# An attention layer with a gated recurrence: the order of TensorE's work inside a step

### What does this kernel compute?

```python
mod = (silu(c) @ wmod).reshape(4, 6, 1, -1)          # sa, ca, ga, sb, cb, gb; |ga|, |gb| at least 0.25
h = layernorm(x) * (1 + ca) + sa
Q, K, V = (proj(h, W, b) for W, b in ((Wq, bq), (Wk, bk), (Wv, bv)))    # h @ W.T + b, by heads
probs = softmax(Q @ K.T / sqrt(16))
out = (probs * where(arange(L) == 0, 0.5, 1.0)) @ V
x = x + ga * (out @ Wo.T + bo)
h = layernorm(x) * (1 + cb) + sb
for t in range(4):                                    # one row of the batch after the other
    f, i = sigmoid(h[t] @ wf.T + cell @ uf.T + bf), sigmoid(h[t] @ wi.T + cell @ ui.T + bi)
    cell = f * cell + i * tanh(h[t] @ wc.T + cell @ uc.T + bc)
x = x + gb * tanh(h @ wo.T + cell @ uo.T + bo)
```

### What was edited?

TensorE computes all four `scoresT` tiles of a step at its start, then a pair of `scores` tiles, the value products, the fill if the step has one (other than `maxT`, which stays at the end), and then the other pair of `scores` tiles. ScalarE's list follows: all four exponentials, then the copy of `acc` in the steps that have one.

```diff
--- before.py
+++ after.py
@@ -604,19 +604,20 @@
 
 
                 for i in range(STEPS):
-                    for n in (0, 1):
+                    for n in range(4):
                         exponents(ph, i, n)
                     if maxima_run(ph, i):
                         for n in (0, 1):
                             max_scores(ph, i, n)
                     if prior or i >= LAG:
                         weigh_values(ph, i)
-                    for n in (2, 3):
-                        exponents(ph, i, n)
+                    beside_values = i in ph.at and ph.at[i][0] != "maxT"
+                    if beside_values:
+                        fill(ph, *ph.at[i])
                     if maxima_run(ph, i):
                         for n in (2, 3):
                             max_scores(ph, i, n)
-                    if i in ph.at:
+                    if i in ph.at and not beside_values:
                         fill(ph, *ph.at[i])
 
             pe.wait_ge(consts, 1)
@@ -660,12 +661,11 @@
         def _(act):
             run = nc.scalar.activation
 
-            def exponentials(ph, i, tiles):
+            def exponentials(ph, i):
                 step = STEPS * ph.b + i
 
                 wait_past(act, pv_done, step - LAG)
-                for n in tiles:
-                    h, qh = T_ORDER[n]
+                for n, (h, qh) in enumerate(T_ORDER):
                     m = 4 * i + n
                     act.wait_ge(scoresT_full, 4 * STEPS * ph.b + m + 1)
                     run(probs[:, step % (LAG + 1), h, qh * HALF:(qh + 1) * HALF], scoresT[ph.turn(m)[0]],
@@ -731,10 +731,9 @@
 
             def steps(ph, prior):
                 for i in range(STEPS):
-                    exponentials(ph, i, (0, 1))
+                    exponentials(ph, i)
                     if i % KT == LAG - 1 and (prior or i >= KT):
                         evacuate_output(ph, i // KT)
-                    exponentials(ph, i, (2, 3))
                     if i in ph.at:
                         evacuate(ph, *ph.at[i])
```

### What did one profiled run look like?

How to read it: one execution, slowest core, us unless ns; L and a number is a source line. 1 busy time by engine, 2 the same in 40 slices (tenths; PEclk the granted TensorE clock), 3 DMA queues, 4 the chain that set the end, 5 groups by cost and what they waited for, 6 DMA issues and landing times.

```text
span 1112.6 us, 16596 instructions
## 1 busy us (share of the span) xinstructions
PE 1033.1 (93%) x5840; PEld 514.1 (46%) x5840; DVE 864.3 (78%) x1652; ACT 657.5 (59%) x1227; POOL 287.3 (26%) x283
## 2 busy tenths in 40 slices
PE   5899999999899999999899999999899999997792
PEld 5653444433344454454344455455343345554682
DVE  6587978888879888888899887676788996613567
ACT  3105776677756767667667767555666775564231
POOL 4200235950233322000433412100430020104225
PEclk9956999999979999999899999999889999999897
DMA  7842123121411331112312422120212110005006
GB/s 255 178 103 30 48 82 119 37 67 36 110 30 57 98 116 37 46 61 63 78 30 87 128 62 56 30 63 17 73 29 69 30 30 2 29 12 218 0 1 207
DMA packets 58147, 78.57 MB, mean 71 GB/s; under 512 B 20816, under 2 KB 39120, under 8 KB 57040
## 3 DMA queue, kind: packets, MB, share of 16 engines
q1 hardware_dynamic: 57872, 77.11, 24.0%
q10 hardware_dynamic: 192, 0.39, 0.2%
HBM read 44.97 MB, written 27.26 MB: 65 GB/s over the span
## 4 chain that ended last, share of the span: by engine, by line
PE 71%; DVE 22%; issue 2%; DMA 2%; POOL 1%; ACT 1%; POOLq 0%; ACTq 0%; SPq 0%; DVEq 0%
PE acc L473 19%; PE scoresT L454 15%; PE scores L431 13%; DVE max_half L781 13%; PE scoresT L487 5%; PE scoresT L489 4%; PE scoresT L488 4%; PE scoresT L497 2%; PE scoresT L506 2%; PE scoresT L499 2%; PE scoresT L498 2%; PE scores L487 1%; PE scoresT L533 1%; PE scores L489 1%; PE scores L488 1%
## 5 line engine op out<-in xcount | busy, mean ns | idle before, releaser
L781 DVE TENSOR_REDUCE max_half<-scores 128x1 f32<-128x512 f32 x1024 | 643.4, 682 | 147.7 <-PE scores L431 146.7
L671 ACT ACTIVATE probs<-scoresT 128x512 f32<-128x512 f32 x1024 | 549.1, 598 | 224.5 <-PE scoresT L454 224.2
L431 PE MATMUL scores<-stack 48*128 48x512 f32 x1024 | 296.7, 441 | 32.9 <-DVE max_half L781 29.2
L473 PE MATMUL acc<-probs,v_now 128*32 128x512 f32 x2048 | 283.3, 626 | 0.4 <-ACT probs L671 0.4
L454 PE MATMUL scoresT<-stack 51*128 51x512 f32 x1024 | 269.6, 499 | 0.2 <-ACT probs L671 0.2
L454 PEld LDWEIGHTS scoresT<-stack 51*128 51x128 f32 x1024 | 104.5, 189 | 268.7 <-ACT probs L671 213.6
L431 PEld LDWEIGHTS scores<-stack 48*128 48x128 f32 x1024 | 146.9, 195 | 109.5 <-DVE max_half L781 100.6
L473 PEld LDWEIGHTS acc<-probs,v_now 128*32 128x32 f32 x2048 | 41.0, 109 | 78.6 <-issue 51.0
L487 PE MATMUL scoresT<-f_hi,w_hi 128*128 128x512 f32 x138 | 61.5, 445 | 6.0 <-issue 3.3
L1117 POOL TENSOR_SCALAR f_hi<-whole 128x512 fp32r<-128x512 f32 x36 | 22.6, 629 | 171.0 <-ACT whole L701 120.3
L1210 POOL TENSOR_SCALAR cell<-cell_sum 128x1024 f32<-128x1024 f32 x8 | 8.4, 1047 | 199.5 <-DVE cell_sum L871 199.5
(11 more groups left out here) (168 smaller groups left out, 1024.7 us busy)
## 6 DMA issues: line engine op xcount, KB each, us to landing
stack<-halves SPq DMA_DIRECT2D x378, 64.0 KB, 2.8
halves<-parts SPq DMA_DIRECT2D x32, 512.0 KB, 3.1
x<-in_x SPq DMA_DIRECT2D x4, 1024.0 KB, 7.4
xn<-in_x SPq DMA_DIRECT2D x3, 1024.0 KB, 5.8
x_spill<-x SPq DMA_DIRECT2D x3, 1024.0 KB, 4.6
pre_spill<-attn SPq DMA_DIRECT2D x12, 256.0 KB, 2.0
stack<-pre_spill SPq DMA_DIRECT2D x3, 1024.0 KB, 7.1
probs<-x_spill SPq DMA_DIRECT2D x12, 256.0 KB, 6.4
```

The costliest lines, as they stand in the source:

```text
L431: mm(scores[m % BANKS][:, :], q_of(slot, h)[0:STACK, kt * P:(kt + 1) * P], k_of(slot, h)[0:STACK, kh * HALF:(kh + 1) * HALF], start=True, ...
L473: one = mm(acc[j:j + 32, :], v_now[:, kt, head * VW:head * VW + 32], probs[:, step % (LAG + 1), h, qh * HALF:(qh + 1) * HALF], start=(kt = ...
L671: run(probs[:, step % (LAG + 1), h, qh * HALF:(qh + 1) * HALF], scoresT[ph.turn(m)[0]], ACT.Exp).then_inc(exp_done, 1)
L781: v.tensor_reduce(max_half[:, hp % 2, col:col + 1], scores[m % BANKS][:, :], AX.X, ALU.max).then_inc(scores_used, 1)
```

### How long did it take before?

| | |
|---|---|
| time, median of 3 runs | 1124.05 us (1108.5 to 1132.28) |
| the profiled execution, its own time | 1114.42 us |
| its span, first to last instruction | 1112.6 us |
| mean granted TensorE clock | 0.950 of full speed |
| TensorE (PE) busy | 1033.1 us, 93% of the span |
| VectorE (DVE) busy | 864.3 us, 78% |
| ScalarE (ACT) busy | 657.5 us, 59% |
| GpSimd (POOL) busy | 287.3 us, 26% |
| chain of waits that ended last | PE 71%, DVE 22%, the rest 7% |

### Did it help?

The edit cost 19.0% of the run time.

The changed kernel takes 1326.74 us (median of 4 runs, 1311.79 to 1329.67) against 1116.64 us before (median of 4): 1.190 times as long, 95% interval 1.182 to 1.197. That is +210 us, where +75 us were forecast.

The account below looks back on a forecast made before the run. The prediction took TensorE to bound the kernel where the change acts. Waits of 54 us at projections and 33 us at norm tiles, less 12 us from spacing, gave +75 us on 1124 us: 1198 us, 8 in 10 between 1150 and 1235 us.

Parts of the forecast that it names:

- The new wait in VectorE's order: Fourth scoresT tile after a VectorE-evacuated fill: stands about 1.6 us at 34 projections (54 us), 1.1 us at norm tiles (33 us).
- any new wait in TensorE's queue is paid almost in full: TensorE's queue: busy 58.84 of 60 us, so little idle time can be won and new waits lengthen the kernel almost fully.
- Tiles that ScalarE evacuates are freed about when wanted, at no cost: Steps whose fill ScalarE evacuates: the bank is free about when TensorE wants it, so the term is no cost.
- The gain from even spacing: Score tiles spaced more evenly: may give back some 12 of the 23.0 us TensorE waited for a freed maximum bank.
- The range: Whole kernel's time: 8 in 10 between 1150 and 1235 us, around a forecast of 1198 us.

### Why was the prediction wrong?

**The main cause of the measured +210 us** is that the fourth `scoresT` tile waits for VectorE's evacuation of the fill, and that TensorE's clock falls after it. The changed kernel waits so in 64 places, 99.4 us in all. With VectorE's list alone made to follow (evacuation between the second and the third maximum) the time fell from 1326.7 to 1170.2 us: 156 of the 210 us. With the waits left in place but filled by repeated matmuls it fell to 1246.5 us, and the mean granted clock rose from 0.871 to 0.948. So some 80 us are the clock, 76 us the waits, and 52 us (1170.2 us against the 1118.2 us of the kernel before, measured beside it) the rest.

**The new wait in VectorE's order: right.** The prediction said that VectorE takes two maxima before it evacuates, that the fourth tile of the next step therefore stands for 1.6 us behind a projection and costs 1.1 us at a `norm`, and that this makes 87 us (54 and 33). The trace has 53.3 us in the 34 projections and 46.1 us in the 30 `norm` steps: 1.57 us each, and 1.54 us, so the `norm` was put too low. The runs put the waits at 76 us.

**The sum had no term for the clock: this is the step that failed.** The prediction took every duration from rows at a clock of 1.00 and counted only standing time: "any new wait in TensorE's queue is paid almost in full". It was paid twice, and the clock cost some 80 us. Behind a wait of 1.52 us the eight value products took 1.93 us instead of 1.06 us, at a granted clock of 0.55 over that stretch. The time at 1.2 GHz rose from 111 to 342 us, TensorE's busy time by 119 us for the same matmuls. Nothing in the rows cited showed such a price; but the trace before hinted at it: of its windows of 60 us between 160 and 940 us the three with a clock below 1.00 (0.89 to 0.91) are among the four in which TensorE was busy for less than 57 us. The Trainium skill, "TensorE: Matmul & The Clock Gate", section "A second HAM failure mode: psum-queue depth-cycling", describes a kernel in which TensorE idles briefly and often between groups of matmuls and its clock goes up and down for it. By that rule the waits of this change cost more than they last, and these traces agree (0.871 with the waits, 0.948 with them filled).

**"Tiles that ScalarE evacuates are freed about when wanted, at no cost": wrong by some 0.4 us in each step with a projection.** Such a step takes 4.30 us instead of 3.92 us, with and without VectorE's wait; one with a transposition takes 3.29 us instead of 3.23 us. With the projection the fourth tile's weights stand for some 0.3 us, and the second of the next `scores` tiles waits for a maximum. The latter is a burst where the prediction spoke of "more even spacing": `scores` tiles 2, 3, 0 and 1 come within 1.28 us (602.53 to 603.81 us) on three banks. The Trainium skill, "TensorEngine Tiling (Array Packing)", section "Key Properties", says that tiles of the array work independently and that a change of tiling mode drains TensorE. The traces fit: four `scoresT` tiles without a wait take 0.47 us up to the next `scores` tile (632.70 to 633.17 us), so they run in pairs, and one alone takes 0.42 us up to the value products (524.51 to 524.93 us in the kernel with the products ahead of the `scores` pair). Some of the 0.42 us can be the change to the value products' tiling. So a fourth tile that comes late may also lose its partner; what that costs was not measured apart.

**The gain from even spacing: right in size, where there is no fill.** The forecast was 12 us; steps without a fill fell from 2.95 to 2.71 us, 57 x 0.24 = 14 us, once VectorE's list followed. In the changed kernel itself these steps took 2.99 us, since the lowered clock reaches into them: with the waits filled they took 2.71 us.

**The range** ended at 1235 us, as if the standing times were the only thing unsure. They were within 15% of the forecast of 87 us (99.4 us in the trace, 76 us by the runs). The term for the clock, which was left out, is as large as they are.

What stays open is the cause of the remaining 52 us. They lie in the steps with a fill: with VectorE's list following, 0.61 us more in each of the 30 `norm` steps and 0.37 to 0.38 us more in each of 70 with a projection, some 45 us, and less than before in the steps without one. How that divides between the fourth tile's short wait for the evacuation and that for the maximum banks is not shown. With the value products put between the pairs of `scores` tiles the second wait was gone and the step still took 4.28 us, but that order has a price of its own; both waits taken away at once was not measured.

### What carries over to other kernels?

Where two engines serve each other through banks, their lists are one schedule: when one engine's list is reordered, look at which instruction of the other's list frees the bank that the moved work takes, and what stands ahead of it there. Here, one reordered evacuation on VectorE was worth 156 us.

When a forecast gives TensorE a new and frequent wait, price it twice: as the wait, and as the work behind it at the lower clock. How long a wait has to be for the second price was not measured; 1.55 us in 64 places cost it here, and with 0.66 us left of each, and matmuls in the rest, the clock was as before. The check is to fill the wait with harmless matmuls and see whether the kernel gets faster.

### What did the runs show of the hardware?

Waits of some 1.5 us in one step of four (64 of 243 with maxima) were enough to take the mean granted clock from 0.950 to 0.871, none of them longer than 2.3 us, and 512 extra matmuls placed in them brought it back to 0.948 and the time down by 80 us, though TensorE still stood for 0.66 us in each of the places. So more work on the limiting engine made this kernel 6% faster (1326.7 to 1246.5 us).

The clock isn't a function of the idle share alone: with the fill alone moved, TensorE was busy for 1140.5 of 1266.5 us (90%) at a clock of 0.914; with the value products first, for 1070.4 of 1193.7 us (90%) at 0.958; with no fill moved, for 1070.8 of 1177.0 us (91%) at 0.969.

And the lower clock can last while TensorE works: with the fill alone moved, it stood at 1.2 GHz for 11.85 us in which TensorE was busy without a gap.
